# Layer 1's value sums: twelve of sixteen key tiles are added between the attentions, for all heads

## What was changed

The sums over key tiles 0 to 11 of all four heads are made in `finish_layer0`, tiles 0 to 7 ahead of `copy_out_last`, tiles 8 to 11 after `copy_row`. `sum_tiles` in `attend_layer1` then adds tiles 12 to 15 in two levels and the early sum in a third. Before, it had four levels, of 8, 4, 2 and 1 tiles' width. Nothing else is changed.

```diff
+        self.early_sum = sb("early_sum", [P, H, DV], F32)
...
+        pair_sums = [sb(f"pair_sums{i}", [P, H, TILES // (i + 1), DV], F32) for i in range(2)]
...
+            def sum_early(i):
+
+                values, pairs = l1.v1[:, :, :, 2:VW + 1], pair_sums[i]
+                first, width, step = (0, TILES, 0) if i == 0 else (2 * TILES, TILES // 2, 3)
+                for t in range(2):
+                    dve.wait_ge(v1_ready[t], (first + 2 * width) // 2)
+                nc.vector.tensor_tensor(pairs[:], values[:, :, first:first + width], values[:, :, first + width:first + 2 * width],
+                                        ALU.add).then_inc(early_summed, 1)
+                dve.wait_ge(early_summed, step + 1)
+                if i == 0:
+                    nc.vector.tensor_tensor(pairs[:, :, 0:2], pairs[:, :, 0:2], pairs[:, :, 2:4], ALU.add
+                                            ).then_inc(early_summed, 1)
+                    dve.wait_ge(early_summed, 2)
+                    nc.vector.tensor_tensor(l1.early_sum[:], pairs[:, :, 0], pairs[:, :, 1], ALU.add
+                                            ).then_inc(early_summed, 1)
+                    return
+                nc.vector.tensor_tensor(pairs[:, :, 0], pairs[:, :, 0], pairs[:, :, 1], ALU.add).then_inc(early_summed, 1)
+                dve.wait_ge(early_summed, 5)
+                nc.vector.tensor_tensor(l1.early_sum[:], l1.early_sum[:], pairs[:, :, 0], ALU.add
+                                        ).then_inc(early_summed, 1)
...
                 dve.wait_ge(negated, 1)
+                dve.wait_ge(early_summed, 6)
...
             second_norm_last()
+            dve.wait_ge(constants_ready, 1)
+            sum_early(0)
             copy_out_last()
             copy_row(QUARTERS - 2)
+            sum_early(1)
             for k in range(SHARED, CHUNKS):
                 copy_v1(k)
             find_exponents()
...
-    LEVELS = NT.bit_length() - 1
+    LEVELS = 3
...
-        tile_sums = sb("tile_sums", [P, TH, DV], F32)
+        tile_sums = sb("tile_sums", [P, PAIR, DV], F32)
...
-                for level in range(LEVELS):
-                    width = TH >> level
-                    pairs = ((values[:, 0:width, :], values[:, width:2 * width, :]) if level == 0 else
-                             (tile_sums[:, 0:width, :], tile_sums[:, width:2 * width, :]))
+                late = NT - 2 * PAIR
+                for level, (to, one, other) in enumerate((
+                        (tile_sums[:], values[:, late:late + PAIR], values[:, late + PAIR:NT]),
+                        (tile_sums[:, 0], tile_sums[:, 0], tile_sums[:, 1]),
+                        (tile_sums[:, 0], tile_sums[:, 0], l1.early_sum[:, h]))):
                     if level > 0:
                         dve.wait_ge(summed, LEVELS * h + level)
-                    nc.vector.tensor_tensor(tile_sums[:, 0:width, :], *pairs, ALU.add).then_inc(summed, 1)
+                    nc.vector.tensor_tensor(to, one, other, ALU.add).then_inc(summed, 1)
```

More of the change, by code:

```diff
@@ L767, in finish_layer0 @@
         row_ready = sem("row_ready")
+        early_summed = sem("early_summed")
         highest_ready = sem("highest_ready")
```

## The computation

```python
def layer0(x, adj):     # clipped, masked attention per chunk of 256 keys, projection, layer norm
    ...
def layer1(h, adj, W, a):
    q = (h @ W).reshape(B, N, H, D)                     # 4 heads of 64: the values
    e = leaky_relu(e_src[:, :, None] + e_dst[:, None])  # slope 0.2
    e = where(adj > 0, e, -9e15)
    attn = softmax(e, axis=2)
    return elu(einsum('bijh,bjhd->bihd', attn, q))
x = layernorm(x + layer0(x, adj))
x = layernorm(x + layer1(x, adj))
```

## Baseline

| what | before |
|---|---|
| time, median of 3 (lowest to highest) | 518.84 us (517.35 to 520.83) |
| the profiled execution: time, span of its slowest core | 520.16 us, 518.4 us |
| spans of the 8 cores | 510.2 to 518.4 us |
| busy on the slowest core: TensorE, VectorE, ScalarE, GpSimd | 472.9, 446.8, 425.2, 282.8 us |
| mean granted TensorE clock, slowest core | 0.965 |
| layer 1's attention on that core, from to | 362.1 to 518.4 us |

### Its profile

How to read it: one execution, slowest core, us unless ns; L and a number is a source line. 1 busy time by engine, 2 the same in 40 slices (tenths; PEclk the granted TensorE clock), 3 DMA queues, 4 the chain that set the end, 5 groups by cost and what they waited for, 6 DMA issues and landing times. The chain is left out here.

```text
span 518.4 us, 18824 instructions; the slowest of 8 cores (510.2 to 518.4 us)
## 1 busy us (share of the span) xinstructions
PE 472.9 (91%) x8145; PEld 370.8 (72%) x8145; DVE 446.8 (86%) x829; ACT 425.2 (82%) x792; POOL 282.8 (55%) x240
## 2 busy tenths in 40 slices
PE   4998997999999999999999979897788999999990
PEld 1554542777777777777777768666788999999990
DVE  0668997999999999999999957983999899999995
ACT  2575994999999999999999962474999999967935
POOL 1559664999999999999999944740000000000011
PEclk9998997999999999999999989999789899999996
DMA  6999970000000000001700000000202002000004
GB/s 164 313 326 321 338 241 1 1 3 4 1 3 2 3 3 1 3 3 32 201 2 3 3 2 1 0 3 0 86 4 83 4 4 87 4 4 5 4 4 162
DMA packets 13635, 31.46 MB, mean 61 GB/s; under 512 B 2480, under 2 KB 7792, under 8 KB 13168
## 3 DMA queue, kind: packets, MB, share of 16 engines
q1 hardware_dynamic: 12528, 28.15, 17.2%
q0 software_dynamic: 1024, 2.10, 1.3%
HBM read 26.02 MB, written 2.13 MB: 54 GB/s over the span
## 5 line engine op out<-in xcount | busy, mean ns | idle before, releaser
L694 POOL TENSOR_TENSOR attend_rest<-attend_probs 128x1024 f16<-128x1024 f32 (+1 forms) x128 | 210.9, 1680 | 12.6 <-ACT attend_probs L618 12.5
L643 DVE SCALAR_TENSOR_TENSOR attend_probs<-attend_s_ps,layer_clip_mask 128x1024 f32<-128x1024 f32 x128 | 156.5, 1224 | 13.8 <-PE attend_s_ps L577 13.8
L618 ACT ACTIVATE attend_probs<-attend_probs 128x1024 f32<-128x1024 f32 x128 | 144.1, 1126 | 10.9 <-DVE attend_probs L643 10.8
L577 PE MATMUL attend_s_ps<-staging_memory,layer_k_parts 128*128 128x512 f16 x512 | 133.3, 385 | 4.5 <-PEq L163 3.8
L627 ACT ACTIVATE attend_o_ps<-attend_o_ps,attend_inverse 128x64 f32<-128x64 f32 x448 | 106.2, 351 | 0.2 <-DVE attend_inverse L650 0.2
L602 PE MATMUL attend_o_ps<-layer_v_split,attend_probs 128*128 128x64 f16 x896 | 95.4, 195 | 0.0
L601 PE MATMUL attend_o_ps<-layer_v_split,attend_probs 128*128 128x65 f16 x896 | 95.1, 192 | 0.0
L604 PE MATMUL attend_o_ps<-layer_v_split,attend_rest 128*128 128x65 f16 x896 | 94.8, 191 | 0.0
L601 PEld LDWEIGHTS attend_o_ps<-layer_v_split,attend_probs 128*128 128x128 bf16 x896 | 87.3, 101 | 7.2
L602 PEld LDWEIGHTS attend_o_ps<-layer_v_split,attend_probs 128*128 128x128 bf16 x896 | 83.2, 97 | 7.2
L604 PEld LDWEIGHTS attend_o_ps<-layer_v_split,attend_rest 128*128 128x128 f16 x896 | 83.5, 99 | 0.0
(11 more groups left out here) (139 smaller groups left out, 869.7 us busy)
## 6 DMA issues: line engine op xcount, KB each, us to landing
project_adj_in<-adjT SPq DMA_DIRECT2D x32, 512.0 KB, 8.0
project_xT_in<-xT SPq DMA_DIRECT2D x4, 512.0 KB, 8.0
layer_k_parts<-project_k_split POOLq DMA_DIRECT2D x32, 64.0 KB, 6.0
staging_memory<-in_x SPq DMA_DIRECT2D x4, 512.0 KB, 9.7
attend_src_row<-src_rows SPq DMA_DIRECT2D x2, 1024.0 KB, 4.9
out<-staging_memory SPq DMA_DIRECT2D x4, 512.0 KB, 3.0
layer_src_row<-src_rows SPq DMA_DIRECT2D x1, 1024.0 KB, 7.0
project_wq_in<-in_Wq SPq DMA_DIRECT2D x1, 258.0 KB, 12.3
```

Source lines behind the costliest of these rows:

```text
L577: mm = nc.tensor.matmul(s_ps[u % S_RING][:, kt, :], l0.k_parts[:, h, keys], l0.q_parts[:, g, h, part], start=part == 0, stop=part == 1)
L618: nc.scalar.activation(probs[u % P_RING][:], probs[u % P_RING][:], ACT.Exp, bias=EXP_BIAS, scale=SCALE).then_inc(probs_ready, 1)
L643: nc.vector.scalar_tensor_tensor(out=probs[u % P_RING][:], in0=s_ps[u % S_RING][:], scalar=-RAW_CLIP, in1=l0.clip_mask[:, KT * j:KT * (j + ...
L694: nc.gpsimd.tensor_tensor(rest[u % P_RING][:, :, start:], words[:, :, start:], halves[:, :, 2 * start + 1::2], ALU.subtract).then_inc(rest ...
```

## Measured

Change in run time: -0.44%.

The changed kernel took 517.65 us (median of 22 runs) beside 519.08 us for the kernel before on the same chips. The ratio is 0.9956 with a 95% interval of 0.9942 to 0.9970, which is 2.3 us less (1.6 to 3.0 us), a change within 1%. Executions in which one half of the chip had a much lower granted clock are left out of the ratio.

What follows compares the result with a forecast made beforehand. On the slowest core TensorE was taken as the chain from 379.19 us, broken by two idle stretches; -1.9 (first stretch) - 0.6 (second) + 0.1 (late copy) = -2.4 us, 518.8 to 516.4 us, range 513.8 to 519.3.

Steps and rivals of the forecast that it cites:

- The forecast of 2.4 us less in all: Whole kernel: -1.9 - 0.6 + 0.1 = -2.4 us, 518.8 to 516.4 us; within 1% given 0.88.
- VectorE is 1.9 us ahead at unit 7: Layer 1's attention: sums of heads 0 and 1 each 1.0 us shorter, so unit 7's positive matrix ends 1.9 us earlier.
- ScalarE, which was taken to be about 1 us ahead: Layer 1's attention: ScalarE's signs are ready about 1 us ahead, so ScalarE does not limit the gain.
- The idle stretch of 2.25 us on the slowest core: TensorE at 400.10 us: waits on the row load started by unit 7's positive matrix; 1.9 of 2.25 us goes away.
- The second idle stretch, in head 1: TensorE on the slowest core at 435.11 us: the idle stretch loses its 0.57 us likewise.
- The chain of cores 0, 2, 4 and 6: On these cores the chain itself runs through both per-head sums, giving the same 1.9 us.
- The later copy: Between the attentions: second early sum starts the copy of 356.51 us 0.5 us late; TensorE has other work, 0.1 us counted.
- The rival: Stall does not follow the load or moves in TensorE's stream, late copy costs 0.5 us: 519.5 us; no separate chance given.

Runs made afterwards that it cites:

- the second profiles: The kernel before and the changed kernel, both unchanged, each profiled again on eight cores; the changed one took 516.31 us beside 520.51 us for the kernel before.

## Looking back

### Why the prediction came true, and where a step of it missed

The main cause of the measured 2.3 us is that VectorE is done sooner with the matrices that TensorE waits for at the end of heads 0 and 1. With the 1 MB loads of the source rows of heads 2 and 3 cut to 8 KB, so that no load could hold TensorE up, the change still shortened the attention from 134.87 to 132.83 us, means of eight cores. Without it the waits were on the negative matrices of units 7 and 15, the last ones of heads 0 and 1; with it head 0 took 36.33 us instead of 37.91 on six cores (37.1 and 37.2 on the two that had a second stretch at half the clock) and head 1 32.11 us instead of 32.79. The forecast of 2.4 us less in all, a change within 1%, held as a sum. Its terms did not all hold:

- **VectorE is 1.9 us ahead at unit 7, the last unit of head 0, by two shorter sums of 1.0 us each.** The mechanism was right and the size too large: 1.58 us. Head 1's sum saved 0.93 us (from its start to the next matrix 0.96 us instead of 1.89), near the forecast 1.0. Head 0's saved 0.66 us (1.50 instead of 2.16), because ScalarE, which was taken to be about 1 us ahead, now made VectorE wait 0.20 us at 382.3 us. The remaining 0.1 us of the shortfall was not traced. The Trainium skill, page "VectorE: DVE Perf Modes", section "The TRN2 errata — SBUF-src ops pay a fixed extra latency per instruction", says that each VectorE operation from SBUF has a fixed cost besides that of its width. The trace agrees: 65 elements took 0.23 us, 130 took 0.29, 520 took 0.69 and 1040 took 1.24.
- **The idle stretch of 2.25 us on the slowest core hangs on head 2's row load and shrinks by 1.9 us.** The first half is right: without the load the stretch was gone, and what remained was the wait for VectorE. The second half took TensorE's arrival there as fixed and left the clock out, and so failed on most cores. The load began 1.6 us earlier (28.5 instead of 30.1 us after the first matmul). Where TensorE still came at 33.9 us, on the 4 of 16 cores of the changed kernel that lost 1.5 us to a second stretch at half the clock, it stood for 0.2 us at most, and head 0 fell from 39.03 us (10 cores of the kernel before with this stretch) to 37.23, close to the forecast 1.9. But 12 of 16 cores had no such stretch and came at 32.5 us, into the load: nine of them stood for 1.1 to 2.7 us. On core 1, the slowest again, it was 1.61 us instead of the 0.35 forecast; it had had the second stretch before (mean granted clock 0.92 in the 22 us ahead of the stall) and did not have it after (1.00). Over all cores what this term was to bring, 1.9 us in head 0, measured 1.21 us (38.60 to 37.39 us, means of 16 cores each).
- **The second idle stretch, in head 1, loses 0.57 us.** It was much undersized: head 1 lost 1.31 us (33.50 to 32.19). 0.69 us is VectorE's, which was not seen as a limit in this head, since the profile of before put the stretch on core 1 down to "issue" alone. The rest is the stall: there the load of head 3's row came 2.8 us earlier (58.9 instead of 61.7 us on the cores that nothing had delayed), and TensorE only about 1.2 us (mean of 16 cores), so the load was mostly through when the next instructions were due. How much of this is head 2's short sum is open: with the sums of heads 2 and 3 long again the time was 0.9946 of the kernel before, not to be told from the changed kernel's 0.9956.
- **The chain of cores 0, 2, 4 and 6 runs through the sums on VectorE, which gives the same 1.9 us.** The chain was read rightly: without the two large row loads TensorE waited for VectorE at the end of head 0 on all eight cores. The gain was not: such cores, without the second stretch at half the clock, had no stall in head 0 before and waited for VectorE instead. With this wait shorter they ran into the load, and their head 0 went from 37.91 (6 cores) only to 37.44 us (12 cores), 0.47 us.
- **The later copy costs 0.1 us.** It cost 0.26 us, on every core alike: both `v1` copies moved by about 0.3 us against the copy ahead of them, and the attention's first sign with them.

The rival, that the stall moves with TensorE's stream and nothing is gained (519.5 us), was half true: on the cores without the second stretch at half the clock a stall took the place of the wait for VectorE. It cost little because the sum had other terms.

That the sum came to 2.3 us where 2.4 was forecast is in part luck: too large a term in head 0 (1.21 measured for 1.9) met too small a one in head 1 (1.31 for 0.57). And one thing is open: with the early sums made but used by nothing, the attention's mean was 135.53 us, 0.8 us below the kernel before's 136.36, and the time 0.9983 of it (0.9954 to 1.0013). So up to 0.8 us of the gain may be the later start's effect on where clock and loads fall, and not the shorter sums'.

### What to carry to other kernels

When an engine's idle stretch is put down to "issue", ask what else it would have waited for a moment later; the wait hidden behind it is what remains when the first is taken away, and only an experiment that removes the first shows it. A large load that starts at a point of the program can meet the instruction refill of a long stream, so ask where the engine will stand when the load begins after the change, and do it for each clock pattern of the cores: here the late cores stood before the change (7 of the 10 late ones) and the early ones after it (nine of 12 for over 1 us). Read small changes inside their stage and over many cores: here the starts of the stage differed by 8 us between cores, and one core's span differed by 5.3 us for an effect of 2.3.

### What was not expected of the hardware

A load of 1 MB in 128 rows to SBUF held back TensorE's instruction packets: on core 1 of the kernel before none came from 394 to 399.9 us, the next started as the load's last 8 KB packet ended and took 0.92 us, and TensorE went on 1.45 us behind it, after 2.25 us of standing (other cores and profiles: none to 2.7 us). With the loads cut to 8 KB the packets came every 3.4 to 5.7 us through the same stretch, and the attentions of the eight cores agreed within 0.06 us instead of 3.0 us. The spread between cores in the kernel before was not the work's, but that of this collision. The clock decided which cores it met, and made no spread by itself: with the loads cut in the kernel before, six cores had a second stretch at half the clock and two had not, and all took the same time. On core 1 the mean granted clock was 0.92 of 2.4 GHz in the 22 us ahead of the stall and 1.00 in the changed kernel, as the windows of both show (first before, then after; columns: window, length, busy us and instructions of PE, PEld, DVE, ACT and POOL, PEclk, DMA share, GB/s):

```profile
378.00:400.10 22.10, 20.91 (x632) 20.79 (x632) 21.46 (x28) 22.10 (x12) 0.00 (x0) 0.92 0.15 50
400.10:407.00 6.90, 4.66 (x103) 4.66 (x104) 5.21 (x10) 6.90 (x5) 0.00 (x0) 0.75 0.01 2
```

```profile
377.00:397.60 20.60, 19.31 (x632) 19.28 (x632) 19.85 (x26) 20.60 (x12) 0.00 (x0) 1.00 0.15 54
397.60:402.70 5.10, 3.49 (x115) 3.40 (x111) 5.08 (x11) 5.10 (x3) 0.00 (x0) 1.00 0.01 3
```

The same 632 matmuls took 20.9 us and 19.3 us. In the 6.9 us after the stall's start the granted clock was 0.75, which is half of the time at 1.2 GHz and half at 2.4; behind the shorter stall of the changed kernel it stayed at 1.00. Stalls of 2.15 and 2.70 us in the second profiles were followed by the lower clock too, others of 1.96 and 2.01 us were not, nor was one of 2.89 us in the kernel with the sums of heads 2 and 3 long. Why one is and another is not was not tried.
